# Expert results of two panels stored in row order and gathered by token, with six units of the last panel moved to the end

## What was changed

Part 1's results are no longer scattered. SyncE stores each tile of 128 rows, as it stands, to a new buffer `yg` (`keep_rows`), and GpSimd gathers them from there by the rows to which the tokens had been sent (`bring`), 16 gathers of 128 rows each. The buffer is zeroed once in the second attention layer. The computing of destinations for part 1 (`tile_ends(dve, 1, ...)` and `destinations(12, 18)`) is left out, and `UNITS` has six of panel 7's units behind group 17. `PART_BASE` lets part 1's rows begin at 0.

```diff
-PART_BASE = (0, PART_ROWS[0])
+PART_BASE = (PART_ROWS[1], 0)
-UNITS = (0, 1, 2, 3, 4, 5, 6, 7, -1, 8, -2, 9, -3, 10, -4, 11, 12, 13, -5, 14, 15, -6, 16, 17, -7, -8)
+UNITS = (0, 1, 2, 3, 4, 5, 6, 7, -1, 8, -2, 9, 10, 11, 12, 13, 14, 15, 16, 17, -3, -4, -5, -6, -7, -8)
+        yg = nc.dram_tensor("yg", [PART_ROWS[1], F], F32)
...
+                    n = PART_ROWS[1] // P
+                    sp.dma_start(yg[:, :].rearrange("(q n) f -> q n f", q=P), zeros.bitcast(F32)[:, 0:F]
+                                 .rearrange("p (o f) -> p o f", o=1).to_broadcast((P, n, F))).then_inc(y_zeroed, 16)
...
-                def results(part):
-                    sp.wait_ge(y_sent[part], 16 * PART_TILES[part])
+                def keep_rows():
+
+                    sp.wait_ge(y_zeroed, 16)
+                    for g in range(GROUPS_FIRST, SLOT_GROUPS):
+                        _, rows = nc.values_load_multi_w_load_instructions(
+                            row_i[0:1, SUB * g:SUB * g + tiles_of(g)], engines=(nc.sync.engine,), min_val=0,
+                            max_val=PART_ROWS[1] - P, skip_runtime_bounds_check_because="counted on the chip")
+                        sp.wait_ge(y_in, g + 1)
+                        for s in range(tiles_of(g)):
+                            sp.dma_start(yg[bass.ds(rows[s], P), :], y_rows(g)[:, s, :]).then_inc(y_kept, 16)
+
+                def results():
+                    sp.wait_ge(y_sent, 16 * PART_TILES[0])
                     whole = ys[0:2 * N, :].rearrange("(p c n) f -> p c (n f)", p=P, c=PANELS)
-                    for c in PART_PANELS[part]:
+                    for c in PART_PANELS[0]:
                         sp.dma_start(yk[c // SUB][:, c % SUB], whole[:, c, :]).then_inc(y_back[c], 16)
...
-                results(0)
-                results(1)
+                keep_rows()
+                results()
...
+                def bring(c, n):
+
+                    k, s = n // SUB, n % SUB
+                    nc.gpsimd.indirect_dma_start(
+                        out=yk[c // SUB][:, c % SUB, (2 * s + k) * F:(2 * s + k) * F + F], out_offset=None,
+                        in_=yg[:, :], in_offset=bass.IndirectOffsetOnAxis(ap=slots[:, c, n:n + 1], axis=0))\
+                        .then_inc(y_back[c], 16)
...
-                for g in range(SLOT_GROUPS):
+                for g in range(GROUPS_FIRST):
                     if g == 3:
                         send(pool, FIRST + 1)
                     give_back(g)
+                pool.wait_ge(y_kept, 16 * PART_TILES[1])
+                for c in PART_PANELS[1]:
+                    for n in range(2 * SUB):
+                        bring(c, n)
...
-                    dve.wait_ge(y_back[c], 16)
+                    dve.wait_ge(y_back[c], 16 if c in PART_PANELS[0] else 16 * 2 * SUB)
...
-                batches = {1: (0, 2), 3: (2, 4), 6: (4, 8), 9: (8, 12), 12: (12, 18)}
+                batches = {1: (0, 2), 3: (2, 4), 6: (4, 8), 9: (8, 12)}
...
-                        tile_ends(dve, 1, tile_table(dve, 1, table_chain[1]))
+                        tile_table(dve, 1, table_chain[1])
```

More of the change, by code:

```diff
@@ L416, in gnn_moe_kernel @@
         padded = sem("padded")
+        y_zeroed = sem("y_zeroed")
         sent = [sem(f"sent{k}") for k in range(ROWS_KEPT)]
@@ L1584, in moe_stage @@
             ids_ready = stage_sem(L + "ids_ready")
-            y_sent = [stage_sem(f"{L}y_sent{k}") for k in range(2)]
+            y_sent = stage_sem(L + "y_sent")
+            y_kept = stage_sem(L + "y_kept")
             y_back = [stage_sem(f"{L}y_back{c}") for c in range(PANELS)]
@@ L1668, in give_back @@
                                                                                axis=0),
-                            in_=y_rows(g)[:, s, :], in_offset=None).then_inc(y_sent[part_of(g)], 16)
+                            in_=y_rows(g)[:, s, :], in_offset=None).then_inc(y_sent, 16)
+                def bring(c, n):
[4 more added lines that the diff above has]
+                        .then_inc(y_back[c], 16)
                 send(pool, FIRST)
-                for g in range(SLOT_GROUPS):
+                for g in range(GROUPS_FIRST):
                     if g == 3:
```

## The computation

```python
gate_logits = x_flat @ Wg + bg + bias
topk_vals, topk_idx = jax.lax.top_k(gate_logits, TOP_K)          # TOP_K = 2
topk_w = jax.nn.softmax(topk_vals, axis=-1)
combine = (jax.nn.one_hot(topk_idx, NUM_EXPERTS) * topk_w[..., None]).sum(axis=1)
h = jax.nn.relu(jnp.einsum('td,edh->teh', x_flat, W1) + b1)
y = jnp.einsum('teh,ehd->ted', h, W2) + b2
x = x + jnp.einsum('ted,te->td', y, combine)
```

## Baseline

| what | before |
|---|---|
| median of 3 runs | 707.98 us (706.72 to 709.02) |
| the profiled execution | 707.82 us, span 706.1 us |
| TensorE busy | 620.2 us (88%) |
| VectorE busy | 572.5 us (81%) |
| ScalarE busy | 464.5 us (66%) |
| GpSimd busy | 298.3 us (42%) |
| scatters of results, L1666 | 36 + 34, together 68.1 us busy, 21.4 us idle just ahead of them |
| last stores of `X` issued by SyncE | from 700.49 on, for 3.94 us |

### Profiler output for the unedited kernel

One profiled execution on the slowest core, in us unless ns is written; L12 is line 12 of the kernel. 1 busy time (PEld: TensorE's weight loads), 2 busy tenths in 40 slices (PEclk: granted clock), 3 DMA queues, 4 the chain that ended last, 5 costly groups with the idle time before them and its releaser, 6 DMA issues.

```text
span 706.1 us, 17227 instructions
## 1 busy us (share of the span) xinstructions
PE 620.2 (88%) x5932; PEld 532.2 (75%) x5932; DVE 572.5 (81%) x1434; ACT 464.5 (66%) x735; POOL 298.3 (42%) x415
## 2 busy tenths in 40 slices
PE   3628899999999999795999999989999989999980
PEld 2526788888888888694788888868787877788870
DVE  5879998988988977789987878797978887757494
ACT  2859888777786872468867575647777546565640
POOL 3312254344352310220032146565766617777771
PEclk9959999999999999897999999999999999999996
DMA  9967788989989800000060041021100216442445
GB/s 163 102 70 60 70 67 80 96 76 88 80 80 95 72 11 0 0 1 17 1 77 17 1 135 32 24 84 27 35 25 8 62 42 142 125 126 71 135 153 163
DMA packets 48947, 47.87 MB, mean 68 GB/s; under 512 B 7494, under 2 KB 42134, under 8 KB 48886
## 3 DMA queue, kind: packets, MB, share of 16 engines
q0 software_dynamic: 22464, 25.08, 31.4%
q1 hardware_dynamic: 25270, 20.44, 12.2%
q10 hardware_dynamic: 1152, 1.57, 0.9%
HBM read 84.74 MB, written 12.66 MB: 138 GB/s over the span
## 4 chain that ended last, share of the span: by engine, by line
PE 44%; issue 4%; POOL 2%; ACT 2%; DVE 1%; DMA 1%; POOLq 0%; DVEq 0%; ACTq 0%
PE PS L1311 31%; PE PS L1724 5%; PE PS L1750 4%; POOL ys L1666 2%; PE PS L1693 1%; PE PS L1718 1%; PE PS L1744 1%; PE PS L1338 1%; ACT work L254 1%; DVE X L1906 1%; DMA V<-ys 1%; PE PS L492 0%; DMA ys<-work,mask 0%; PE PS L506 0%; ACT work L1356 0%
## 5 line engine op out<-in xcount | busy, mean ns | idle before, releaser
L1311 PE MATMUL PS<-V,work 128*128 128x258 f16 x4048 | 458.4, 275 | 33.4 <-DVE work L1202 17.2
L1311 PEld LDWEIGHTS PS<-V,work 128*128 128x128 fp8e4 x4048 | 394.0, 98 | 96.0 <-issue 40.9
L254 ACT ACTIVATE work<-s_row,s_big 128x512 uint8<-128x512 f32 (+1 forms) x268 | 211.7, 862 | 77.4 <-DVE work L1197 70.8
L1197 DVE TENSOR_TENSOR work<-mask,work 128x512 uint32<-128x512 uint32 x128 | 94.8, 740 | 58.8 <-PE PS L1311 46.1
L246 DVE TENSOR_SCALAR work<-s_row,neg_s 128x512 uint8<-128x512 f32 (+1 forms) x244 | 141.0, 580 | 0.5 <-ACT s_row L907 0.5
L210 POOL DMA_DIRECT2D raw<-in_adj x128 | 70.7, 557 | 120.3 <-DVE turned L219 101.5
L1219 DVE TENSOR_TENSOR work<-mask,work 128x512 uint32<-128x512 uint32 x126 | 93.4, 741 | 0.1
L582 POOL DMA_INDIRECT xs<-mask x56 | 62.4, 1115 | 33.1 <-issue 16.6
L1356 ACT ACTIVATE work<-PS,AC 128x258 f32<-128x258 f32 x128 | 51.9, 475 | 36.7 <-PE PS L1311 32.9
L1506 POOL TENSOR_TENSOR work<-work 128x258 f32<-128x258 f32 x56 | 44.4, 803 | 71.9 <-ACT work L1356 68.5
L228 ACT ACTIVATE mask<-turned 128x2048 uint16 (+2 forms) x36 | 61.6, 1714 | 8.2 <-DVE turned L219 8.2
(11 more groups left out here) (211 smaller groups left out, 583.2 us busy)
## 6 DMA issues: line engine op xcount, KB each, us to landing
raw<-in_adj POOLq DMA_DIRECT2D x128, 128.0 KB, 6.2
mask<-xs SPq DMA_DIRECT2D x70, 64.5 KB, 1.9
s_row<-s_rows SPq DMA_DIRECT2D x14, 256.0 KB, 3.3
V<-ys SPq DMA_DIRECT2D x7, 512.0 KB, 4.9
X<-in_x SPq DMA_DIRECT2D x8, 256.0 KB, 5.3
mask<-in_L_ffn_W SPq DMA_DIRECT2D x2, 1024.0 KB
out_x<-X ACTq DMA_DIRECT2D x24, 64.0 KB
xs<-raw SPq DMA_DIRECT2D x2, 516.0 KB
```

What stands on the lines that cost most here:

```text
L254: last = nc.scalar.activation(gate8[j % 2][:, :, s], s1_row[:, w % 2, :], ACT.Relu, scale=BIG, bias=s2_big[:, SUB * j + s:SUB * j + s + 1])
L1197: nc.vector.tensor_tensor(m1, adj_w, gate8[j % 2].rearrange("p i s -> p (i s)").bitcast(U32), ALU.bitwise_and).then_inc(m1_ready, 1)
L1311: last = nc.tensor.matmul(acc(ib, m), lhs[:, s, ib * P:ib * P + P], V[m][:, SUB * j + s, :], start=(j == 0 and s == 0), stop=(j == PANELS ...
```

## Measured

Change in run time: +1.7%.

The kernel takes 720.41 us (720.21 to 721.42) against 707.9 us of the kernel before (the median of four runs): the ratio is 1.0172, 95% interval 1.0151 to 1.0194, so it is 1.7% slower. The profiled execution has a span of 718.7 us against 706.1.

What follows compares the result with a forecast made beforehand. VectorE, late and full, was taken to bound the end: combining from 678, about 21.5 us to 699.5, two combines at 2.30 to 704.1, stores 3.4, span 707.5 against 706.1. Forecast 709.2 us, between 704.5 and 712.5.

Steps and rivals of the forecast that it cites:

- GpSimd's back-to-back scatters set the end before, and the change takes that away: GpSimd's queue: 70 scatters, the last landing at 694.3, set the end; 23 (29 us) leave, 16 gathers (20.5 us) enter.
- Zeroing the new buffer is early and off the path: Filling the new buffer with zeros, early in the kernel, was claimed to lie off the path; no time was added.
- Group units follow each other every 4.1 us, so the last group is copied near 672: Part 1's groups: from group 9 at 632.5, one every 4.1 us, group 17 starting near 665.4 and copied near 672.
- From that copy to the first combine, 6 us: After group 17's copy near 672: three stores end near 674, panel 0's load lands near 678, where combining begins.
- VectorE's stretch of 21.5 us, two more combines of 4.6 and the stores of 3.4: Kernel's end: VectorE full about 21.5 us to 699.5, two combines at 2.30 to 704.1, last stores 3.4.
- The gathers end at the same moment as VectorE's stretch: GpSimd's 16 gathers, from about 676 at 1.28 us each and 2.43 to land, end near 699.
- Rival: without the routing work on VectorE the last group is copied three to four us earlier: Group 17 copied three to four us earlier, combining from near 674, end following the gathers at 704 us; faster had 0.27.
- The predicted span: End of the profiled execution, put at 707.5 us against 706.1 before.
- The forecast time, 709.2: Whole kernel's predicted time, 709.2 us, between 704.5 and 712.5.
- no change: Whole kernel's time within 0.3% of before: chance 0.40, against faster 0.27 and slower 0.33.

## Review

### Why the prediction was wrong

Two terms failed. The zeroing of the new buffer was put at nothing, and moved the start of the combining by 4.4 us; the pace of the groups was put at 4.1 us where 4.93 was measured, which moved it by 5.5.

**The main cause.** GpSimd's scatters had set the end. The change took them away, but VectorE now starts late and is full to the end. The first panel's combine (the adding of a panel's expert results to `X`) began at 671.5 us before and at 689.3 after, and from there VectorE was full to the end of the last combine at 715.2. Step by step, in measured medians: the kernel before with the new order of units alone took 712.1 us (before 708.3 in the same runs); with the row stores and gathers as well, and the zeroing issued late (behind the attention layer's last row of scores), 715.8; with the zeroing where the change has it, 720.4. That is 3.8 us for the order, which packs all five panel combines and five of panel 7's combines into one stretch of VectorE; 3.7 for the stores and gathers; and 4.6 for the zeroing. In the second step VectorE waited 4.0 us for panels 0 to 4, which SyncE reads back only behind the last store. But this order is not all of the 3.7: with SyncE reading them back first, and the zeroing unmoved, the median fell by only 1.1 us (720.4 to 719.3, within the spread of the runs), as VectorE then waited 4.1 us for the last gather.

**Nor is there a gain beneath those three.** With the old order of units, SyncE reading panels 0 to 4 back ahead of the stores, and the zeroing late, the stores and gathers took 716.1 us (708.9 before in those runs): GpSimd stood idle for 24.2 us until the last group was stored, and then had 20.3 us of gathers to issue. Of the scatters in the kernel before, seven were still to be started when the last group was copied at 682.9 (the rest had overlapped TensorE's work), and the last landed at 694.3. The gathers are fewer, 16 for 23, but all of them wait for the last group. The timelines of ScalarE and of GpSimd before, with the last group's copy and the first and the last of the seven scatters:

```profile
682.36 0.59 ACT L1802 COPY work<-PS 128x512 f32<-128x512 f32 x1 [0.71 <-PE PS L1750]
```

```profile
684.02 0.97 POOL L1666 DMA_INDIRECT ys<-work,mask  x1 [0.30 <-issue]
...
691.83 0.96 POOL L1666 DMA_INDIRECT ys<-work,mask  x1 [0.30 <-issue]
```

For the pace of the groups (a group is up to four tiles of sorted rows, one unit of TensorE's work) the chain of waits before, 560 to 707 us, has these rows; each is the start of a group's first matmuls, two pairs of groups with no panel-7 unit (one expert over the whole of panel 7, which isn't sorted) between them:

```profile
591.04 1.97 PE PS L1724 x24
...
595.92 2.21 PE PS L1724 x24
...
607.20 1.91 PE PS L1724 x24
...
612.20 2.22 PE PS L1724 x24
```

Point by point:

- *GpSimd's back-to-back scatters set the end before, and the change takes that away.* Right: GpSimd's share of the chain falls from 2% to 0.
- *Zeroing the new buffer is early and off the path.* Wrong. The zeros took 25.2 us to land, and the row of scores for the third panel, issued just behind them on SyncE, took 25.0 us, where the median of these rows is 3.7. ScalarE waited 3.8 us for it and VectorE 2.3. With the zeroing issued behind the last row the kernel took 715.8 us in place of 720.4. The Trainium skill, "DMA: Bandwidth & Descriptors", section "Queues, rings and completion order", says that each DMA engine consumes the descriptors of a queue in ring order; the trace agrees, with 25.0 us beside 25.2. No run put the zeros on another queue, so the order in the queue was not told apart from DMA engines that are full (a mean busy share of 0.94 in 356 to 386 us, against 0.40 before).
- *Group units follow each other every 4.1 us, so the last group is copied near 672.* Mis-sized: 4.93 us a unit, and the copy came at 682.3; with the zeroing late it came at 677.0. The 4.1 was read from one pair of units behind a panel-7 unit. Groups without one had been slower in the same trace, 4.88 us (591.04 to 595.92) and 5.00 us (607.20 to 612.20), and the sum left them out. With fixed weight columns in place of loaded ones the pace fell to 3.24 us, so it was TensorE's loading and use of column registers. A panel-7 unit has fixed columns, and the group behind it runs faster; the order alone, which moved four such units (2.9 us each, 11.6 together) from ahead of the last group, brought its copy forward by only 5.8 us (682.4 to 676.6).
- *From that copy to the first combine, 6 us.* Nearly right: 6.4 us after the copy's end (682.9 to 689.3), and 7.4 with the zeroing late, where SyncE was still issuing the stores of the group before.
- *VectorE's stretch of 21.5 us, two more combines of 4.6 and the stores of 3.4.* Right: 21.2, 4.5 and 3.5.
- *The gathers end at the same moment as VectorE's stretch.* Right, at a later time: the last was issued by 709.1, the stretch ended at 710.5. With SyncE reading panels 0 to 4 back ahead of the stores, VectorE's wait for data moved to the last gather (4.1 us), and the kernel took 719.3.
- *Rival: without the routing work on VectorE the last group is copied three to four us earlier.* It isn't: with the new order of units and the routing work still in, its copy began at 676.6; with the routing work gone and the zeroing late, at 677.0.

The predicted span was 707.5, the measured one 718.7. The combining started 11.3 us late against the prediction (689.3 for 678): 4.4 from the zeroing, 5.5 from the pace of the units up to the copy's end and 1.4 from SyncE's stores. That VectorE, late and full, would set the end was right. The forecast time, 709.2, stood for a loss of 1.3 us, and no change had been given the larger chance; the measured loss is 12.5 us. The sign alone says little for the sum.

### What to carry to other kernels

When a queue that is issued back to back is replaced by fewer transfers, ask which of them can start before the last producer is done: 23 scatters that overlap the work can end before 16 gathers that all wait. When one engine's tail is shortened, sum up the next engine's tail from its own earliest start, here 25.9 us of VectorE, and see which semaphore now releases it. And put a bulk fill on a queue behind the last small transfer that feeds a running stage, not ahead of it.

### What the runs showed of the hardware that was not expected

Matmuls of 128 columns whose weights are addressed by registers loaded at run time took 96 ns each in the groups' units (in the kernel with the zeroing late), against 63 ns with fixed addresses. The granted clock was 1.00 in both stretches, the 2.4 GHz level. The trace of the kernel before shows 62 ns for the group behind a panel-7 unit (24 in 1.48 us), and these 24 are addressed by loaded registers too, so such an address does not cost the difference every time. The Trainium skill, "TensorE: Matmul & The Clock Gate", section "Wait — 56ns, not 53.3ns?", gives about 62 ns per matmul that TensorE's sequencer spends when hardware decoding is off; the figure agrees with the 62 and 63 ns, but no run here shows which way they were decoded. How much of the 33 ns is the loading of the registers and how much their use was not separated.

The issue of one row of scores held SyncE for 21.2 us behind the zeros: the three issues of that line in 350 to 420 us have 340 ns at the least, 375 at the median and 21183 at the most.
